# Decoder block: row maxima added to stacked queries by matmuls, silu from expert chunk 10, constants in idle TensorE steps

### What does this kernel compute?

```python
# cross-attention, per batch of 2; lq = 256, lv = 512, 16 heads, d = 8
scores = einsum('bhqd,bhkd->bhqk', qh, kh) / sqrt(d)
p = softmax(scores, axis=-1)
x = x + einsum('bhqk,bhkd->bhqd', p, vh)...reshape @ Wo.T
# experts: every expert on every token, then the two chosen are weighted and added
scores = softmax(flat @ router_weight.T + router_bias)
topk_w, topk_idx = top_k(scores, 2)
gu = einsum('th,ehn->ten', flat, gate_up_proj) + gate_up_bias
gate = minimum(gu[..., :256], 7.0)
up = clip(gu[..., 256:], -7.0, 7.0)
act = (up + 1.0) * gate * sigmoid(1.702 * gate)
down = einsum('tei,eih->teh', act, down_proj) + down_bias
out = (down of the chosen two * topk_w).sum
```

### Which lines change?

The maxima of a unit no longer pass through `nmp` and a DMA. GpSimd writes the three parts into a tile with the layout of the stacked queries, zero elsewhere; TensorE copies the unit's stacked queries into PSUM with an identity matmul (512 columns) and adds the transposed parts by four matmuls (128 columns each); ScalarE copies all 128 x 512 back to `qst`. `SILU_FROM` goes from 20 to 10. Three of the silu products (chunks 18 to 20) are done on VectorE. The exponential of the second batch's router becomes a power of e on GpSimd. Matmuls on constants (`keep_clock`) are added at two places ahead of and in the steps 8 and 9, and the wait for `x1_ready` is moved from the transposed scores to behind those of step 8.

```diff
-SILU_FROM = 20
+SILU_FROM = 10
+SHARED = (18, 19, 20)
...
-        nmq = sb("nmq", [P, 2, 2, 2, HD2, 2], bf16)
-        nmp = sb("nmp", [4 * HD2, 2, S], bf16)
+        nmq = sb("nmq", [P, 2, 2, 2, 2, HD2, SLOTS], bf16)
...
-            def stack_maxima(u):
-                b, quad = unit(u)
-                sp.wait_ge(m7_read, use["maxima", u] + 1)
-                sp.dma_start(qst[TERMS:P:SLOTS, 2 * quad:2 * quad + 2, b, :], nmp[:, u % 2, :]).then_inc(d_nm[u], 16)
...
+        def silu_times_up(pool, n):
+            m, c = n // NC, n % NC
+            pool.wait_ge(u3_ready, n + 1)
+            pool.wait_ge(th_ready, n + 1)
+            if n - 1 in SHARED:
+                pool.wait_ge(silu_act_ready, n - SILU_FROM)
+            if c == 0:
+                pool.wait_ge(dn_ps, m - AHEAD + 1)
+            nc.gpsimd.tensor_tensor(act_sb[:, m % AHEAD, c, :], th[:, n % 2, :], u3[:, n % 2, :], ALU.mult).then_inc(silu_act_ready, 1)
...
+            for n in range(Y2_CHUNK, NX * NC):
+                if n == ROUTER_CHUNK - 1:
+                    pool.wait_ge(lg_ready, B)
+                    nc.gpsimd.tensor_tensor(ex[:, 2:4, :], base[:, :, :], lg[:, 2:4, :], ALU.pow).then_inc(ex_ready, 1)
+                if n not in SHARED:
+                    silu_times_up(pool, n)
...
             def max_rows(u):
                 act.wait_ge(m7_full, use["maxima", u] + 1)
-                if u >= 2:
-                    act.wait_ge(d_nm[u - 2], 16)
-                nc.scalar.activation(nmp[:, u % 2, :], ps[0:4 * HD2, M7, 0:S], ACT.Copy).then_inc(m7_read, 1)
+                b, quad = unit(u)
+                nc.scalar.activation(qst[:, 2 * quad:2 * quad + 2, b, :], psb(M7).rearrange("p (g q) -> p g q", g=2), ACT.Copy).then_inc(m7_read, 1)
...
+                if n == SILU_FROM:
+                    act.wait_ge(half_ready, 1)
+                    nc.scalar.activation(warm[:, :], mhalf[:, 0:1], ACT.Silu)
...
+                if n - 1 in SHARED:
+                    silu_times_up(n - 1)
...
-                if n == ROUTER_CHUNK:
+                if n == ROUTER_CHUNK + 1:
                     top_two(1)
...
-                    last = [mm(ps[0:4 * HD2, M7, j * P:(j + 1) * P], nmq[:, b % 2, j, :, :, :].rearrange("p s j g -> p (s j g)"), identb,
-                               start=True, stop=True) for j in two][-1]
+                    bb, quad = unit(b)
+                    mm(psb(M7), identb, qst[:, 2 * quad:2 * quad + 2, bb, :], start=True, stop=False)
+                    for gg in two:
+                        for j in two:
+                            last = mm(ps[:, M7, gg * S + j * P:gg * S + (j + 1) * P], nmq[:, b % 2, j, gg, :, :, :].rearrange("p s j t -> p (s j t)"), identb,
+                                      start=False, stop=(gg == 1 and j == 1))
...
             outputs1(2)
+            pe.wait_ge(m7_read, use["q2", 0] + 1)
+            keep_clock(M7, 2)
             outputs1(3)
+            keep_clock(M7, 3)
...
-                    pe.wait_ge(x1_ready, B)
...
-                    pe.wait_ge(d_nm[(g - LAG2) // 4], 16)
+                    pe.wait_ge(m7_read, use["maxima", (g - LAG2) // 4] + 1)
...
+                if g == LAG2:
+                    pe.wait_ge(x1_ready, B)
+                if LAG2 <= g < LAG2 + LAGV:
+                    keep_clock(6, 2)
```

More of the change, by code:

```diff
@@ L48 @@
 GATE = 1.702
-SILU_FROM = 20
+SILU_FROM = 10
+BASE = float(np.exp(1.0))
+SHARED = (18, 19, 20)
 ONES2 = float(np.uint32(0x3F803F80).view(np.float32))
@@ L96, in build @@
         mhalf = sb("mhalf", [P, 2])
+        base = sb("base", [P, 2, NE])
         rstd = sb("rstd", [P, 3, NT])
@@ L173, in build @@
         d_qst = [sem(f"d_qst{k}") for k in range(B * NPAIR)]
-        d_nm = [sem(f"d_nm{u}") for u in range(UNITS)]
         d_out = sem("d_out")
@@ L271, in stack_queries @@
                     sp.dma_start(qst[:, pair, b, :], qparts[2 * pair * HD2:2 * (pair + 1) * HD2, :, b * S:(b + 1) * S]).then_inc(d_qst[b * NPAIR + pair], 16)
-            def stack_maxima(u):
-                b, quad = unit(u)
-                sp.wait_ge(m7_read, use["maxima", u] + 1)
-                sp.dma_start(qst[TERMS:P:SLOTS, 2 * quad:2 * quad + 2, b, :], nmp[:, u % 2, :]).then_inc(d_nm[u], 16)
             stack_keys(0, range(NPAIR))
             stack_queries(0, range(NPAIR))
[L281 to L291, removed]
+            stack_keys(1, range(NPAIR))
+            stack_queries(1, range(NPAIR))
             for b in range(B):
@@ L300, in split_max @@
             b, quad = unit(u)
-            m = m2[:, 2 * b:2 * b + 2, 4 * quad:4 * quad + 4].rearrange("p i (g s) -> p i s g", s=2)
+            m = m2[:, 2 * b:2 * b + 2, 4 * quad:4 * quad + 4].rearrange("p i (g s) -> p i g s", s=2)
             k = u % 2
@@ L307, in split_max @@
                 pool.wait_ge(m7_full, use["maxima", u - 2] + 1)
-            nc.gpsimd.tensor_copy(nmq[:, k, :, :, 0, :], m).then_inc(pchain, 1)
+            part = lambda t: nmq[:, k, :, :, :, t, TERMS]
+            nc.gpsimd.tensor_copy(part(0), m).then_inc(pchain, 1)
             pool.wait_ge(pchain, 3 * u + 1)
-            nc.gpsimd.tensor_tensor(nmr[:, :, :, :], m, nmq[:, k, :, :, 0, :], ALU.subtract).then_inc(pchain, 1)
+            nc.gpsimd.tensor_tensor(nmr[:, :, :, :], m, part(0), ALU.subtract).then_inc(pchain, 1)
             pool.wait_ge(pchain, 3 * u + 2)
-            nc.gpsimd.tensor_copy(nmq[:, k, :, :, 1, :], nmr[:, :, :, :]).then_inc(pchain, 1)
+            nc.gpsimd.tensor_copy(part(1), nmr[:, :, :, :]).then_inc(pchain, 1)
             pool.wait_ge(pchain, 3 * u + 3)
-            nc.gpsimd.tensor_tensor(nmq[:, k, :, :, 2, :], nmr[:, :, :, :], nmq[:, k, :, :, 1, :], ALU.subtract).then_inc(nmq_ready, 1)
+            nc.gpsimd.tensor_tensor(part(2), nmr[:, :, :, :], part(1), ALU.subtract).then_inc(nmq_ready, 1)
         def gate_times_up(pool, n):
@@ L326, in _ @@
             nc.gpsimd.memset(mhalf[:, :], -0.5).then_inc(half_ready, 1)
+            nc.gpsimd.memset(base[:, :, :], BASE).then_inc(half_ready, 1)
             nc.gpsimd.memset(kparts[:, TERMS:SLOTS, :].rearrange("p a b -> p (a b)").bitcast(fp32), ONES2).then_inc(ones_ready, 1)
             nc.gpsimd.memset(qparts[:, TERMS:SLOTS, :].rearrange("p a b -> p (a b)").bitcast(fp32), 0.0).then_inc(ones_ready, 1)
-            nc.gpsimd.memset(nmq[:, :, :, :, :, :].rearrange("p a b c d e -> p (a b c d e)").bitcast(fp32), 0.0).then_inc(ones_ready, 1)
+            nc.gpsimd.memset(nmq[:, :, :, :, :, :, :].rearrange("p a b c d e f -> p (a b c d e f)").bitcast(fp32), 0.0).then_inc(ones_ready, 1)
             nc.gpsimd.memset(vaug[:, NKT:, :, :], 0.0).then_inc(vaug_clear, 1)
-            pool.wait_ge(half_ready, 1)
+            pool.wait_ge(half_ready, 2)
             for b in range(B):
@@ L367, in _ @@
                     split_max(pool, UNITS - 1)
-                    for chunk in range(Y2_CHUNK):
+                    for chunk in range(SILU_FROM):
                         gate_times_up(pool, chunk)
+                    for chunk in range(SILU_FROM, Y2_CHUNK):
+                        silu_times_up(pool, chunk)
                 pool.wait_ge(var_ready, B + 1 + k)
                 nc.gpsimd.tensor_tensor(rstd[:, n, 2 * b:2 * b + 2], veps[:, n, 2 * b:2 * b + 2], mhalf[:, 0:2], ALU.pow).then_inc(rstd_ready, 1)
[L372 to L380, removed]
+            for n in range(Y2_CHUNK, NX * NC):
[4 more added lines that the diff above has]
+                    silu_times_up(pool, n)
         @block.scalar
@@ L448, in single @@
                     nc.scalar.activation(cwT[:, cols], ps[0:NE, M7, 0:S], ACT.Copy).then_inc(m7_read, 1)
-                if kind == "router":
+                if kind == "router" and b == 0:
                     act.wait_ge(lg_ready, b + 1)
@@ L538, in _ @@
                 expert_half(n)
-                if n == SILU_FROM:
-                    act.wait_ge(half_ready, 1)
-                    nc.scalar.activation(warm[:, :], mhalf[:, 0:1], ACT.Silu)
             half_tanh(NX * NC - 1)
@@ L723, in top_two @@
                 dve.wait_ge(cw_ready, b + 1)
[L725 to L728, removed]
+                halves = min(max(SILU_FROM // NC - NE * b, 0), NE)
+                if halves < NE:
+                    last = nc.vector.tensor_scalar(cwh[:, tt, halves:], cw[:, tt, halves:], 1.0 / GATE, None, ALU.mult)
+                if halves > 0:
+                    last = nc.vector.tensor_scalar(cwh[:, tt, 0:halves], cw[:, tt, 0:halves], 0.5, None, ALU.mult)
+                link(last)
             single("q2", 0)
@@ L760, in expert_chunk, with silu_times_up @@
                     combine(COMBINES[n])
+            def silu_times_up(n):
+                m, c = n // NC, n % NC
+                dve.wait_ge(th_ready, n + 1)
+                dve.wait_ge(silu_act_ready, n - SILU_FROM)
+                if c == 0:
+                    dve.wait_ge(dn_ps, m - AHEAD + 1)
```

(3 more changed lines are left out.)

### What did one profiled run look like?

One profiled execution on the slowest core, in us unless ns is written; L12 is line 12 of the kernel. 1 busy time (PEld: TensorE's weight loads), 2 busy tenths in 40 slices (PEclk: granted clock), 3 DMA queues, 4 the chain that ended last, 5 costly groups with the idle time before them and its releaser, 6 DMA issues.

```text
span 143.7 us, 3204 instructions
## 1 busy us (share of the span) xinstructions
PE 124.3 (87%) x1133; PEld 76.3 (53%) x1134; DVE 115.2 (80%) x290; ACT 81.6 (57%) x180; POOL 43.4 (30%) x85
## 2 busy tenths in 40 slices
PE   5899888468957995997999899999899899699991
PEld 2256666333222342443453454555687698489991
DVE  6467797879997796997999688564889997997873
ACT  3035713930146785996979598784544657556530
POOL 8351002027240202022021224432443662454640
PEclk9999999999996899999999999999999999999999
DMA  4999508654770024020000000000000000010001
GB/s 112 358 325 367 163 7 157 137 85 66 138 146 18 0 45 71 12 35 9 0 5 11 0 0 5 5 0 0 5 0 0 5 0 0 0 37 0 2 5 37
DMA packets 8256, 8.49 MB, mean 59 GB/s; under 512 B 809, under 2 KB 6321, under 8 KB 8241
## 3 DMA queue, kind: packets, MB, share of 16 engines
q1 hardware_dynamic: 7952, 7.47, 21.6%
q10 hardware_dynamic: 288, 0.82, 1.9%
HBM read 4.75 MB, written 0.26 MB: 35 GB/s over the span
## 4 chain that ended last, share of the span: by engine, by line
PE 51%; DVE 22%; DMA 11%; ACT 6%; issue 6%; POOL 1%; SPq 0%; DVEq 0%; ACTq 0%; POOLq 0%
PE ps L1065 9%; PE ps L1080 9%; PE ps L1083 8%; DMA qst<-nmp 7%; PE ps L1104 6%; DVE m L788 5%; PE ps L1038 4%; PE ps L1022 4%; DVE xbo L780 3%; ACT pT L482 3%; DMA xs<-x 3%; DMA qst<-qparts 2%; DVE stats L559 2%; PE ps L884 1%; DVE xn L571 1%
## 5 line engine op out<-in xcount | busy, mean ns | idle before, releaser
L788 DVE TENSOR_REDUCE m<-ps 128x2 f32<-128x1024 f32 x32 | 38.1, 1219 | 4.0 <-PE ps L1022 3.7
L482 ACT ACTIVATE pT<-ps 128x512 f32<-128x512 f32 x64 | 34.5, 590 | 9.9 <-PE ps L1038 9.7
L1022 PE MATMUL ps<-kst,qst 64*128 64x512 bf16 x64 | 18.6, 391 | 5.1 <-DMA qst<-nmp 3.1
L322 POOL TENSOR_TENSOR big<-big 128x256 f32<-128x256 f32 x20 | 15.6, 780 | 21.4 <-DVE big L753 21.4
L1080 PE MATMUL ps<-xnT,wexp 128*128 128x256 f32 x64 | 20.2, 397 | 1.8 <-DVE big L750 1.8
L520 ACT ACTIVATE big<-ps,bup 128x256 f32<-128x256 f32 x32 | 15.0, 469 | 11.2 <-PE ps L1083 10.9
L1065 PE MATMUL ps<-pT,vaug 128*32 128x256 f32 x256 | 21.3, 406 | 0.0
L1038 PE MATMUL ps<-qst,kst 64*128 64x256 bf16 x128 | 19.2, 278 | 0.3 <-ACT pT L482 0.2
L1083 PE MATMUL ps<-xnT,wexp 128*128 128x256 f32 x64 | 19.0, 379 | 0.0
L750 DVE TENSOR_SCALAR big<-ps,w 128x256 f32<-128x256 f32 x32 | 15.3, 477 | 2.7 <-PE ps L1080 2.2
L1104 PEld LDWEIGHTS ps<-wexp,big 128*128 128x128 f32 x128 | 15.9, 192 | 1.1 <-issue 0.6
(11 more groups left out here) (135 smaller groups left out, 166.0 us busy)
## 6 DMA issues: line engine op xcount, KB each, us to landing
wexp<-gu SPq DMA_DIRECT2D x1, 2048.0 KB, 11.6
kst<-kparts SPq DMA_DIRECT2D x16, 128.0 KB, 3.2
qst<-qparts SPq DMA_DIRECT2D x16, 64.0 KB, 2.5
ctx_sb<-ctxT ACTq DMA_DIRECT2D x1, 512.0 KB, 5.0
w<-pack SPq DMA_DIRECT2D x1, 412.0 KB, 5.5
w<-pack ACTq DMA_DIRECT2D x1, 290.0 KB, 3.7
xs<-x SPq DMA_DIRECT2D x2, 128.0 KB, 4.6
out<-xbo SPq DMA_DIRECT2D x2, 128.0 KB, 1.8
```

The lines of the kernel that those rows point to most:

```text
L322: nc.gpsimd.tensor_tensor(gu3[:, n % 2, :], g1[:, n % 2, :], u3[:, n % 2, :], ALU.mult).then_inc(gu3_ready, 1)
L482: nc.scalar.activation(pT2[:, g % RING, 1 - k:4:2, :], psb(4 + k).rearrange("p (j q) -> p j q", j=2), ACT.Exp, scale=float(HD2) ** -0.5).t ...
L788: nc.vector.tensor_reduce(m2[:, qt, 2 * pair:2 * pair + 2], ps[:, s2_bank(g):s2_bank(g) + 2, :], AX.X, ALU.max, negate=True).then_inc(m2_r ...
L1022: last = mm(psb(s2_bank(g) + s), qst[half, pair, b, qt * P:(qt + 1) * P], kst[half, pair, b * SK:(b + 1) * SK], start=True, stop=True)
```

### How fast was the old version?

| what | value |
|---|---|
| median of 3 runs | 144.89 us |
| the profiled execution's own time | 145.51 us |
| its span in the profile | 143.7 us |
| TensorE matmul busy | 124.3 us (87%) |
| VectorE busy | 115.2 us (80%) |
| ScalarE busy | 81.6 us (57%) |
| GpSimd busy | 43.4 us (30%) |
| mean granted TensorE clock | 0.987 |

### Faster or slower?

New time over old: 0.9935, so faster.

The changed kernel took 143.88 us, the median of 20 runs (143.59 to 144.34). The kernel before took 145.21 us in the 20 runs beside it (143.5 to 148.76). The ratio is 0.9935 with a 95% interval of 0.9915 to 0.9954, about 0.9 us (145.21 x 0.0065); the medians lie 1.3 us apart. A ratio leaves disturbed runs out, so it can differ from the quotient of two medians. Forecast were 141.3 us and a range of 138.6 to 144.6: the direction and the range held. The gain is about a quarter of the 3.6 us forecast by the ratio and a little over a third by the medians.

A forecast was written before the change was run, and what follows sets the result against it. TensorE was taken to bound the kernel nearly everywhere the change acts. DMA wait -3.1, clock -1.0, expert idle time -2.0 and added matmuls +2.5 summed to -3.6 us, so 141.3 us, between 138.6 and 144.6.

The forecast's parts named there:

- 3.1 us of DMA waits: Attention steps: TensorE's three waits on the DMA carrying the row maxima, 3.1 us, would be removed.
- 1.0 us of clock: Stretch from 42 to 56 us, clock 0.88 of full speed: constants should give back about 1.0 of 1.7 us.
- 2.5 us of added TensorE work: Maxima matmuls of eight units: more TensorE work, of which about 2.5 us lie where TensorE is dense.
- the 0.35 estimated: A unit's maxima, one matmul of 512 columns and four of 128: 0.35 us more per unit, pipelined.
- 2.0 of the 2.9 idle us of TensorE in the expert stretch: Expert stretch, 101 to 124 us: ten products leave VectorE, three return, table load moves; 2.0 us of TensorE idle credited.
- the forecast's reading that the load held the stretch up: Expert stretch: the 1.28 us table load ahead of chunk 20, with the tanh chunks' extra products, holds up TensorE.
- the unlikely case: Unpipelined matmuls cost 0.8 us per unit, copies delay exponentials, GpSimd's power holds up second top two: 147 us.
- The case within 1%: Whole kernel: time within 1% of the kernel before, chance 0.15; faster by over 1% had 0.74, slower 0.11.

### Why the gain was smaller than forecast

**Main cause.** The change gained about 1 us where 3.6 us were forecast, mainly because the half of it in the expert layer, forecast to give 2.0 us, gained nothing. From its first to its last chunk that layer took 54.76 us before and 54.92 us after; with the expert half put back alone the kernel took 143.86 us, as the whole change did (143.88). The freed time was taken by two new costs: a table load of silu, 1.28 us, at a place where ScalarE's next work was awaited, and a power of 128 x 16 elements on GpSimd, 2.90 us, which holds up the second top two or, as in the change, pushes it one chunk down. The gain that was left is the clock's, as the next part shows.

**The attention half came near its forecast by luck: its gain is the clock's.** The forecast took 3.1 us of DMA waits and 1.0 us of clock off and put 2.5 us of added TensorE work on, net 1.6. Measured: the first expert chunk began 1.76 us earlier, of which 0.39 us is an earlier first load of x in that execution, so about 1.4 us. The DMA wait went from 3.1 us to none, and a unit's maxima hold TensorE 0.55 us, some 0.3 us more than before, near the 0.35 estimated. But from 44 to 48 us the granted clock was 0.57 before, 3.4 us of it at the lower of its two levels (1.2 GHz), and 1.00 (2.4 GHz) after, which alone is worth 4.00 x 0.43 = 1.7 us. So by these figures the new work and the waits that came with it cost about 1.7 + 3.1 - 1.4 = 3.4 us (an estimate), not 2.5, and ate the 3.1 us of DMA waits.

The times say the same. Of 38 executions of the kernel before, run beside the experiments, ten had a granted clock of 0.997 or more, and took 143.28 to 143.85 us, median 143.5; fourteen had 0.986 to 0.988, as the profiled execution with its one dip had (0.987), with a median of 145.0 us. The changed kernel had 0.998 or more in all twenty, and took 143.88 us; with the expert half put back the nine executions at 0.997 or more had a median of 143.85 us. With the clock equal, then, the change gains nothing and is 0.3 to 0.4 us slower; what it gains is that the dip seldom comes. Below 0.997 were 28 of the 38 executions of the kernel before, none of the twenty of the changed kernel and 7 of the 48 of its variants. Whether the constants, the missing DMA wait or the moved wait for `x1_ready` keeps the clock up was not tried. From 40 to 44 us, ahead of the dip, TensorE was busy 1.87 us before the change and 2.77 us after. No trace shows the kernel before at the full clock, so how long it waits for the DMA there is open.

**The step that failed: 2.0 of the 2.9 idle us of TensorE in the expert stretch credited, because VectorE loses ten products and the table load moves to a place where ScalarE has room.** The credit measured nothing. VectorE did become freer (from about 90% busy to some 81%), but TensorE stayed idle 2.3 us there and the stretch kept its length. Two parts of the argument were wrong.

- *The load had cost nothing where it was, and cost 1.2 us where it went.* Before, it ran from 120.90 to 122.18 us, inside the second top two on VectorE (120.37 to 122.9), and ScalarE's next work waited another 1.06 us for VectorE anyway, so the forecast's reading that the load held the stretch up was wrong. The forecast saw that the load may hold up the transposed outputs at chunk 10, and still counted that place as room; before the change it had stood idle there only 0.91 us ahead of the copy of batch 1's transposed outputs, which TensorE's order waits for, and the load takes 1.28 us. With tanh for silu and so without the load, the kernel took 142.49 us and the chunks 53.70 us. Moving it just behind that copy did not help (144.10 us): it then held up the up columns of chunk 11, VectorE for 1.65 us, and the residual of batch 1.
- *The power was named only in the unlikely case, and not priced.* A power of 128 x 2 stood in the profile with 0.69 us; the forecast's sum has no term for one of 128 x 16, and it took 2.90 us. The exponential that it replaces had taken 0.22 us on ScalarE. With an addition in its place and the top two back behind chunk 19 the kernel took 142.77 us; with the power and the top two at that same place 144.50 us. So the operation's length cost 1.5 us of chunk time at that place. In the change VectorE did not wait for it, since the top two had moved one chunk down; the power and the move together cost 1.1 us.

The two costs, 1.2 and 1.1 us, add up to 2.3 us, about the 2.0 us that the forecast had credited to the expert half; that both could be had at once was not tried. The Trainium skill, ScalarE: Activation LUTs, section What ACT_TABLE_LOAD costs, gives the load as about 1283 ns and a drain of about 1380 ns beside it for every switch to another set. The trace agrees on the load, 1.28 us; a drain does not show in it, since the instruction ahead ended 0.02 us before the load began and the next one began at 103.86 us, 0.02 us behind its end at 103.84.

**The range and the chances.** The range held the median (143.88 in 138.6 to 144.6), but only at its slow end. The case within 1%, which came true (0.9935), had 0.15, too little for a sum of three gains of which one rested on idle time alone. That the median lay in the range owes something to the clock, whose return was worth more (about 1.5 to 1.7 us) than the 1.0 us forecast.

### What carries over to other kernels?

Idle time of the bounding engine can be given back only if every operation that moves into the stretch has a place of its own there: before crediting it, look at what the moved operation ran beside at its old place (here the top two, so it was free) and what stands right behind it at the new one. When an operation changes its engine, price it by its own element count: scale the nearest row by size before calling it small. Before a gain is credited to a removed wait, hold executions with the same granted clock against each other: here that comparison leaves no gain. Taking back one half of a two-part change, and then one suspected operation at a time with its place held fixed, told in six runs what the sum of busy times could not.

### What did the runs show of the hardware?

A power on GpSimd took 0.70 us for 128 x 2 elements and 2.90 us for 128 x 16, about 0.16 us per further column ((2.90 - 0.70) / 14), where an addition of the same 128 x 16 operands took 0.22 us. The five bf16 matmuls of 1,024 columns in all that replace a DMA held TensorE 0.55 us; behind them stands a copy of 128 x 512 on ScalarE, 0.60 us, where one of 32 x 256 took 0.36 us. The eight DMAs of the kernel before took 2.2 us (median) from issue to landing, and the three on its chain of waits account for 2.81 to 3.39 us each.

The time of the kernel before went with its granted clock: medians of 143.5 us at 0.997 or more, 145.0 us at 0.986 to 0.988 and 146.1 us at 0.975 to 0.976, in 10, 14 and 11 executions. In its trace the dip shows in the matmuls: one group of eight took 1.08 us at 44.75 us and 0.64 us at 48.93 us. The changed kernel's 20 runs lie within 0.75 us of each other, those of before within 5.3 us. Which operation of the change brought that was not tested, but with the attention part alone ten runs lie within 1.3 us.
